# VectorE makes the next gate block's weight sums behind the additions to C22

## What was changed

In the blocks 1 to 14 of each pass, `gate_wsum(p, r + 1)` stands behind the two additions to C22 (and the drain that follows them) instead of ahead of `gate_sums`. The leading block (`r = 0`) keeps its place, and the last block's `wsum` (the first sums of the hidden layer) keeps its own.

```diff
                     gate_end(p, r - 1)
                 elif p == 0:
                     stats(NT - 1)
-                if r + 1 < NB:
+                if r == NB - 1:
+                    wsum(p * 2 * HST)
+                elif not (r > 0):
                     gate_wsum(p, r + 1)
-                else:
-                    wsum(p * 2 * HST)
                 if 0 < r <= 12:
                     gate_sums(p, r - 1)
                 if n == 0:
@@ -923,6 +923,8 @@
                 add_w(n, r, e1[p], 5, 0, GP5)
                 add_w(n, r, ta, 5, 1, GP5)
                 v.drain()
+                if r > 0 and r < NB - 1:
+                    gate_wsum(p, r + 1)
                 gate(n, 2, ta, NB + r, G22, r, e1[p])
                 v.wait_ge(s_gp, NGG * n + GP4[1])
                 gate(n, 3, bank(6 * r + 1), NB + r, G21, r, tbb)
```

## The program it belongs to

```python
def _L0_ffn_ref(x, w1_w, w1_s, w2_w, w2_s, h1_w, h1_s, h2_w, h2_s, w3_w, w3_s):
    D_IN, D_HID = (1024, 4096)
    def _tlin(x, w, s):
        return jnp.einsum('bsi,oi->bso', x, w) * s
    h = jax.nn.silu(_tlin(x, w1_w, w1_s)) * _tlin(x, w2_w, w2_s)
    h = jax.nn.gelu(_tlin(h, h1_w, h1_s), approximate=False)
    h = jax.nn.gelu(_tlin(h, h2_w, h2_s), approximate=False)
    return _tlin(h, w3_w, w3_s)

x = _layernorm(x + _L0_attn_ref(x, L0_attn_filt), axis=-1)
x = _layernorm(x + _L0_ffn_ref(x, ...), axis=-1)
```

## The kernel as it stood

| | us |
|---|---|
| time, median of 3 runs | 2393.45 |
| the profiled execution: its own time | 2393.78 |
| the profiled execution: its span on the slowest core | 2392.2 |
| TensorE matmuls busy | 2372.2 (99%) |
| VectorE busy | 1379.3 (58%) |
| ScalarE busy | 553.7 (23%) |
| the gate's matmuls (L449), share of the chain that ended last | 15% |

### Its profile

The page is one execution under the profiler, slowest core; times in us unless marked ns, Lnnn a source line. Parts: engine busy times, 40 slices in busy tenths (PEclk is TensorE's granted clock), DMA queues, the critical chain, the costliest instruction groups (busy, mean ns, idle before and its releaser), DMA issues.

```text
span 2392.2 us, 30873 instructions; the slowest of 8 cores (2389.7 to 2392.2 us)
## 1 busy us (share of the span) xinstructions
PE 2372.2 (99%) x10942; PEld 1066.4 (45%) x10942; DVE 1379.3 (58%) x2159; ACT 553.7 (23%) x835; POOL 187.7 (8%) x359
## 2 busy tenths in 40 slices
PE   9999999999999999999999999999999999999998
PEld 3444444444444444444444444444444444444443
DVE  8987887544444845454437787545454844444434
ACT  5333455111111111111101455211111111111100
POOL 0000000000000000000100000000000000000100
PEclk9999999999999999999999999999999999999999
DMA  7675654454555555555694654455555555555591
GB/s 217 199 195 132 101 84 73 80 87 87 86 86 88 88 88 89 88 88 86 107 207 116 101 89 73 78 88 87 86 86 87 88 88 88 88 88 87 98 195 71
DMA packets 86598, 247.58 MB, mean 103 GB/s; under 512 B 24096, under 2 KB 24096, under 8 KB 86448
## 3 DMA queue, kind: packets, MB, share of 16 engines
q0 software_dynamic: 51008, 185.69, 46.6%
q1 hardware_dynamic: 35440, 59.91, 8.4%
HBM read 404.95 MB, written 20.97 MB: 178 GB/s over the span
## 4 chain that ended last, share of the span: by engine, by line
PE 94%; DVE 2%; DMA 1%; DVEq 1%; issue 1%; SPq 0%; ACT 0%; ACTq 0%; POOLq 0%
PE pp L534 63%; PE pp L449 15%; PE pp L557 9%; PE pp L328 2%; PE pp L329 2%; PE pp L330 2%; DMA stg<-x 1%; DMA x1f<-Pb 0%; DMA wq<-h 0%; DVE R L834 0%; DVE R L835 0%; DVE ws L823 0%; DVE R L833 0%; DVE R L832 0%; DVEq L643 0%
## 5 line engine op out<-in xcount | busy, mean ns | idle before, releaser
L534 PE MATMUL pp<-R,ws 128*128 128x512 bf16 x5120 | 1146.8, 379 | 0.4 <-DVE ws L823 0.4
L534 PEld LDWEIGHTS pp<-R,ws 128*128 128x128 bf16 x5120 | 500.9, 98 | 604.7 <-issue 0.9
L820 DVE TENSOR_TENSOR ws<-wq 128x512 bf16<-128x512 bf16 x256 | 108.5, 424 | 698.8 <-DMA wq<-h 389.4
L534 PE MATMUL pp<-R,wq 128*128 128x512 bf16 x2048 | 483.8, 379 | 0.0
L534 PEld LDWEIGHTS pp<-R,wq 128*128 128x128 bf16 x2048 | 200.4, 98 | 241.6
L1155 ACT ACTIVATE tb<-pp 128x512 f32<-128x512 f32 x64 | 38.2, 597 | 1043.3 <-PE pp L534 1043.3
L1301 POOL DMA_DIRECT2D wq<-h x256 | 135.1, 528 | 1453.1 <-PE pp L534 1371.8
L1096 ACT ACTIVATE R<-tb,scl_sb 128x512 bf16<-128x512 f32 x256 | 177.4, 718 | 228.6 <-DVE tb L851 191.2
L557 PE MATMUL pp<-R 128*128 128x512 bf16 x1024 | 221.3, 379 | 0.0
L823 DVE TENSOR_TENSOR ws<-wq 128x1024 bf16<-128x1024 bf16 x256 | 175.2, 685 | 0.0
L822 DVE TENSOR_TENSOR ws<-wq 128x1024 bf16<-128x1024 bf16 x256 | 175.2, 685 | 0.0
(11 more groups left out here) (131 smaller groups left out, 1674.9 us busy)
## 6 DMA issues: line engine op xcount, KB each, us to landing
wq<-h POOLq DMA_DIRECT2D x256, 512.0 KB, 5.7
R<-w POOLq DMA_DIRECT2D x62, 512.0 KB, 13.0
stg<-x SPq DMA_DIRECT2D x22, 1024.0 KB, 6.9
wq<-w POOLq DMA_DIRECT2D x34, 512.0 KB, 7.0
Rf<-x1f SPq DMA_DIRECT2D x16, 512.0 KB, 24.7
out<-Rf SPq DMA_DIRECT2D x32, 256.0 KB, 2.3
x1b<-x1b SPq DMA_DIRECT2D x16, 256.0 KB, 6.7
x1f<-x1f SPq DMA_DIRECT2D x8, 512.0 KB, 7.5
```

The lines of the kernel that those rows point to most:

```text
L534: mm = t.matmul(bank(7 * rr + j), w[:, b * 128:(b + 1) * 128], R[:, a, 4 * q + b, :], start=q == 0 and b == 0, stop=q == 3 and b == 3)
L820: v.tensor_add(e[:, 0:512], quad(0, 1), quad(3, 4))
```

## On the chip

Slower: a run takes 1.4% more time than it did.

The changed kernel takes 2426.26 us against 2393.76 us of the kernel before, run beside it: a ratio of 1.0135 with a 95% interval of 1.0121 to 1.0149, 32.5 us more. (A part of the runs on this chip show a lower TensorE clock on one die or both, whatever the kernel; the ratios and times here leave such runs out, or are medians that they move by at most 0.3 us.) The change removes no work and adds none, and TensorE's program is the same instruction for instruction.

What follows compares the result with a forecast made beforehand. The prediction took TensorE to bound the kernel, also in the gate. A stop of about 1.0 us in each of 28 blocks, 28 us in all, added to 2393.45 us gave 2422 us, with a range from 2402 to 2440 us.

Steps and rivals of the forecast that it cites:

- onto the path: In the gate, VectorE, with spare time before, was to become part of what paces the kernel through the moved weight sums.
- the ring: Gate chain: GP6, GP7, copy, `ta` addition, weight sums, gates 2 and 3, `c4` addition, silu, Y copy, next GP6; 13.23 us.
- The size of the stop: TensorE waits ahead of GP6 for about 1.0 us a block, 13.23 us against 12.22 us.
- the sum: GP6 to `ta` addition's end 6.89 us, from there to the copy's end 3.58 us, weight sums 2.76 us: 13.23 us.
- The number of stops, 28: One TensorE stop ahead of GP6 in each of the 28 blocks behind a moved sum, 28 us in all.
- the stop of 1.46 us in the second pass: A TensorE stop of the kernel before, in the second pass, which the change may remove; no gain was put on it.
- The rival of the clock falling after each stop: TensorE's clock falls after every stop, some 2 us lost each, 2478 us in all; held unlikely, over 2% slower given 0.16.

## Review

### Why the prediction was right

The main cause is settled: at its new place the weight-sum work of 2.7 us lies in a chain of dependent steps that runs once round per block over TensorE, ScalarE and VectorE and back, and makes a turn 13.43 us long where TensorE needs 12.22 us. TensorE therefore loses 1.21 us in each of 27 blocks, nearly all of it in a stop in front of the third product, GP6: 32.7 us in all. The kernel went from 2393.76 to 2426.26 us, 32.5 us more.

- That VectorE, busy for 58% of the time, would come onto the path: right. Before, the weight sums lay where VectorE had time to spare (behind them it still waited 0.50 us for TensorE ahead of gate 1); now the addition into `c4`, which frees the banks that the next block's first product is copied to, stands behind them. With the moved sums halved in width the kernel took 2397.25 us, with one more operation in them 2446 us, and with that operation added to the kernel before, at the old place, the turn stayed at 12.22 us (2396.2 to 2398.6 us in all).
- That the ring goes through the addition into `c4`, the silu and the copies: right. With the silu put behind the copies in the changed kernel, it took 2410.67 us.
- The size of the stop, about 1.0 us (a ring of 13.23 us less the 12.22 us of a block): a little small, for the ring measured 13.43 us. The handover from the copy's end to TensorE, for which the sum had no term (it said only that handovers add a little), costs 0.14 us, and VectorE sits idle for 0.35 us ahead of the sums where it was 0.16 us ahead of gate 2 before; from gate 2 to the copy's end it is 0.11 us shorter than before, and the sums' 2.74 us came as forecast (2.76). So 1.21 and not 1.0 us a stop, and 32.5 and not 28 us.
- The number of stops, 28: there are 27. In the first pass the block behind the long stop of 3.91 us has none: TensorE's granted clock is half there, the sixteen matmuls ahead of GP5 take 3.57 and 3.18 us for eight and not 1.89, and so the copy is done 1.3 us before GP6 starts.
- That the stop of 1.46 us in the second pass may go away: it did, and gives back about 1.4 us. Four turns that are 0.36 to 0.42 us longer than the others, which the prediction did not have and whose cause is open, take about as much again; that these two cancel is luck.
- The rival of the clock falling after each stop: it did not fall. Over a turn with its stop the granted clock is 1.00, that is 2.4 GHz, and eight matmuls behind a stop take 1.89 us, the full pace.

The Trainium skill, "Perfetto Trace Analysis", section "Optimization Strategy", says that the same gap coming back on the engine that should be full can mean that there is not enough SBUF or PSUM for the next tile. It fits this trace in the bare fact: each of the 27 gaps waits until ScalarE has emptied a PSUM bank. But the runs show that here the remedy is the order of the work that empties them; the number of banks was the same in the kernel whose block takes 12.22 us.

### What to carry to other kernels

Before moving work within an engine that has time to spare, follow the ring that comes back to the same instruction one block later, over all engines, and add up what the work makes of it; the engine's busy share does not tell. Work that nobody waits for soon belongs behind the operations that free a buffer for the busiest engine, not ahead of them. Read the price of a repeated stop from start to start, since the idle time in the rows (0.87 us) can leave out more than a quarter of it (1.21 us).

### What the runs showed of the hardware

- 27 stops of TensorE of about 1.2 us, one every 13.43 us, left its granted clock at 1.00 (over the 176 us that hold 13 of them and over the 214 us that hold the other 14), while one stop of 3.91 us in the same trace was followed by 4 us at 0.50. "TensorE: Matmul & The Clock Gate" in the Trainium skill, section "A second HAM failure mode: psum-queue depth-cycling", tells of a kernel in which frequent short pauses between groups of matmuls made the clock go up and down; no such fall shows here.
- Instructions that follow each other without waiting overlap a little: two of VectorE's additions of 0.68 us started 0.59 us apart, and ScalarE's silu of 0.72 us held up the copy behind it by 0.63 us. Taking the silu out of the chain gave back 0.57 us, less than that distance and well under its length.
